# Weighted sums of two heads beside every score step, in place of four heads beside every second

**Profile.** How to read it: one execution, slowest core, us unless ns; L and a number is a source line. 1 busy time by engine, 2 the same in 40 slices (tenths; PEclk the granted TensorE clock), 3 DMA queues, 4 the chain that set the end, 5 groups by cost and what they waited for, 6 DMA issues and landing times. The chain is left out here.

```text
span 1072.4 us, 20850 instructions
## 1 busy us (share of the span) xinstructions
PE 807.4 (75%) x6984; PEld 501.4 (47%) x6984; DVE 713.5 (67%) x1613; ACT 472.6 (44%) x980; POOL 386.0 (36%) x614
## 2 busy tenths in 40 slices
PE   0665668988888888764988765698888988638993
PEld 0542335655555555433654433454455554325662
DVE  7768365686686686544788864287878799744442
ACT  1112324655655654441222212465666655424552
POOL 9301423244454442230444441112324423315562
PEclk9886768899999988666999986878788777659997
DMA  7000242312312301001000002943234440000000
GB/s 214 1 0 1 98 87 33 65 30 37 65 35 30 63 25 40 2 1 40 1 2 0 0 1 95 147 76 57 52 59 75 76 51 2 1 1 5 34 29 34
DMA packets 65191, 44.59 MB, mean 42 GB/s; under 512 B 10240, under 2 KB 63808, under 8 KB 65120
## 3 DMA queue, kind: packets, MB, share of 16 engines
q1 hardware_dynamic: 65120, 43.68, 20.5%
HBM read 30.05 MB, written 13.43 MB: 41 GB/s over the span
## 5 line engine op out<-in xcount | busy, mean ns | idle before, releaser
L419 PE MATMUL at<-qs,ks 114*82 114x164 f16 (+1 forms) x1024 | 165.9, 270 | 34.5 <-ACT pr L583 14.2
L437 PE MATMUL at<-pr,vp 82*32 82x164 f32 x2048 | 146.6, 366 | 10.0 <-ACT pr L586 9.9
L419 PEld LDWEIGHTS at<-qs,ks 114*82 114x82 f16 (+1 forms) x1024 | 103.7, 134 | 105.3 <-DVE pr L724 30.1
L701 DVE TENSOR_REDUCE mx<-at 82x3 f32<-82x492 f32 (+1 forms) x192 | 112.9, 605 | 46.6 <-PE at L382 45.1
L724 DVE TENSOR_SCALAR pr<-at 82x328 f32<-82x328 f32 x256 | 112.4, 488 | 44.3 <-PE at L419 43.7
L1236 POOL TENSOR_TENSOR hl<-hid,hh 128x328 f16<-128x328 f32 x112 | 91.8, 819 | 115.6 <-DVE hh L1160 115.6
L583 ACT ACTIVATE pr<-at 82x328 f32<-82x328 f32 x256 | 105.8, 436 | 61.3 <-PE at L419 58.3
L841 POOL TENSOR_TENSOR ol<-on,oh 128x164 f16<-128x164 f32 x64 | 31.9, 498 | 211.9 <-ACT oh L618 211.9
L586 ACT ACTIVATE pr<-pr 82x1312 f32<-82x1312 f32 x64 | 82.9, 1295 | 35.1 <-DVE pr L724 35.0
L382 PE MATMUL at<-ks,qs 112*82 112x164 f16 x512 | 76.0, 257 | 17.9 <-DVE mx L701 17.7
L335 POOL TENSOR_TENSOR qkl<-qc,qkh 128x328 f16<-128x328 f32 x56 | 45.2, 808 | 94.6 <-ACT qkh L575 94.2
(11 more groups left out here) (239 smaller groups left out, 1532.9 us busy)
## 6 DMA issues: line engine op xcount, KB each, us to landing
qs<-bounce SPq DMA_DIRECT2D x112, 82.0 KB, 3.2
ks<-bounce SPq DMA_DIRECT2D x112, 82.0 KB, 4.0
bounce<-qkh SPq DMA_DIRECT2D x32, 164.0 KB, 2.3
bounce<-qkl SPq DMA_DIRECT2D x32, 164.0 KB, 2.7
out<-ot SPq DMA_DIRECT2D x8, 328.0 KB
tx<-in_txt SPq DMA_DIRECT2D x4, 512.0 KB, 6.6
raw_w<-in_L_ffn_w SPq DMA_DIRECT2D x2, 1024.0 KB, 7.0
xs<-in_x SPq DMA_DIRECT2D x3, 576.0 KB, 7.0
```

The source lines that it names most:

```text
L419: m = pe.matmul(expb[g % ER][0:SH, kt * S:(kt + 1) * S], ks[par][0:KX, c * JJ + jj, bb * S + kt * SH:bb * S + (kt + 1) * SH], qs[par][hh][ ...
L437: m = pe.matmul(avb[c][32 * jj:32 * jj + 32, hh * S:(hh + 1) * S], vp[par][:, bb, kt, c * JJ + jj, hh, :], pr[:, t % PR, jj, kt * S:(kt + ...
L701: v.tensor_reduce(mx[:, bb, qt, 8 * hh + p0:8 * hh + p0 + n], maxb[u % 2][0:SH, 0:n * S].rearrange("p (h k) -> p h k", h=n), AX.X, ALU.max ...
```

**Timings so far.**

- time, median of 3 runs: 1073.24 us (1072.33 to 1078.49)
- profiled execution: its own time / its span: 1074.44 / 1072.4 us
- mean granted TensorE clock: 0.84
- busy: TensorE, VectorE, ScalarE, GpSimd: 75%, 67%, 44%, 36%
- weighted sums L437: matmul instructions, busy, mean of one: 2048, 146.6 us, 366 ns
- scores L419: matmul instructions, busy, idle before: 1024, 165.9 us, 34.5 us
- idle of TensorE before L437: 10.0 us
- first layer's attention, 250 to 350 us: TensorE / VectorE / ScalarE busy, clock: 84.45 / 72.17 / 56.91 us, 1.00
- second layer's attention, 700 to 800 us: the same: 86.42 / 81.04 / 62.54 us, 0.81

**Task.**

```python
# layer 0 (x = layernorm(h); q and k are normalised per head)
logits = jnp.einsum('bhsd,bhtd->bhst', q, k) / (math.sqrt(Dh) * T)
att = jax.nn.softmax(logits, axis=-1)
out = jnp.einsum('bhst,bhtd->bhsd', att, v)
# layer 1
scores = jnp.clip(jnp.einsum('bhqd,bhkd->bhqk', Q, K) * scale, -10.0, 10.0)
attn = jax.nn.softmax(scores, axis=-1)
out = jnp.einsum('bhqk,bhkd->bhqd', attn, V)
```

**Patch.** Each call of `weighted` now does two of the four heads, at every step, in place of four heads at every second step. The last matmul of a group so comes one step later (`q == 3`), and the copies of the far halves move one step on; the normalisation stays at its step.

```diff
                     def weighted(i, t, q, par):
                         bb, c, hh = t // 4, t // 2 % 2, t % 2
-                        if q % 2:
-                            return
-                        kt = q // 2
+                        kt, j0 = q // 2, q % 2 * (JJ // 2)
...
-                        for jj in range(JJ):
+                        for jj in range(j0, j0 + JJ // 2):
                             m = pe.matmul(avb[c][32 * jj:32 * jj + 32, hh * S:(hh + 1) * S], vp[par][:, bb, kt, c * JJ + jj, hh, :],
...
-                        if kt == 1:
+                        if q == 3:
                             m.then_inc(s["av"], 1)
...
                             exponentials(i, g)
-                            if not first and g == 3 + LAG:
+                            if not first and g == 4 + LAG:
                                 far_halves(l, 3)
-                            if g in (11 + LAG, 19 + LAG, 27 + LAG):
-                                far_halves(i, (g - 11 - LAG) // 8)
+                            if g in (12 + LAG, 20 + LAG, 28 + LAG):
+                                far_halves(i, (g - 12 - LAG) // 8)
```

**Predicted.** The prediction took TensorE to hold both attention stages, busy 84 to 88%, with VectorE nearly as full in the second layer. It summed 1073 + 58 (pairs) + 17 (far copies) = 1148 us, range 1105 to 1190.

**After the run.** Change in run time: +10.4%.

| | before | after |
|---|---|---|
| time, median | 1073.84 us | 1186.36 us (1183.43 to 1187.97) |
| ratio, 95% interval | | 1.1036 (1.1011 to 1.1060) |
| profiled execution: time / span | 1074.44 / 1072.4 us | 1187.89 / 1185.8 us |
| first to last score matmul, first layer | 159.9 to 471.8: 311.9 us | 158.5 to 501.6: 343.1 us |
| first to last score matmul, second layer | 682.5 to 928.8: 246.3 us | 710.9 to 1042.7: 331.8 us |

The kernel is 10.4% slower. All of it lies in the two attention stages: 31 us in the first layer, 85 us in the second; the rest of the execution is some 3 us shorter.

What follows compares the result with a forecast made beforehand.

Steps and rivals of the forecast that it cites:

- +58 us for the pairs: Both attention stages: 256 old groups at 0.34 us extra each give about 87 us; TensorE's idle time absorbs perhaps a third.
- +17 us for the copies of the far halves: Second layer: copies moved behind the same step's 1.28 us exponential make VectorE wait, 62 us in all, mostly hidden.
- The wait of VectorE for the exponential and the far copies: Second layer: VectorE, going straight from clamp to normalisation, waits for 1.28 + 0.66 us on ScalarE, 32 times, 62 us.
- the four score banks ahead and VectorE's 15% idle time hide most: +17 us: Second layer: of VectorE's 62 us of waiting, score banks ahead and idle time hide most, leaving +17 us.
- its first two heads alone already span 0.35 us: Weighted sums: two heads span 0.35 of four heads' 0.49 us, so halving a group hardly shortens it.
- The estimate of 0.27 to 0.33 us from a pair's start to the next matmul: Weighted sums: a pair holds TensorE for 0.27 to 0.33 us, where a group of four holds it 0.41 us.
- 0.10 us for entering the strips: Weighted sums follow scores after 0.24 us, scores follow maxima after 0.14; the 0.10 us difference is paid twice as often.
- a third is absorbed at an unchanged mean clock of 0.84: Attention stages: about 87 us for pairs at mean clock 0.84; TensorE's idle 12 to 16% takes perhaps a third, leaving +58 us.
- the strongest way to the other side: Pairs fill steps evenly, strips cost half a group, 34.5 and 10.0 us of waits mostly vanish: about 1043 us; faster 0.04.

**Why the prediction was right on the side, and short on the size.**

The prediction was slower, 1148 us between 1105 and 1190; 1186.36 us were measured, +112 us where +75 were forecast. Slower was right, and both mechanisms it named are there, but their sizes were nearly the wrong way round: +58 us for the pairs (two heads at every step) and +17 us for the copies of the far halves, which moved one step later. The pairs alone (far copies at their old steps) cost 3.0%, about 33 us; the later far copies alone (groups of four) cost 5.5%, about 59 us; both together 10.4%. By stage, the first layer grew by 31 us and the second by 85 us. That the time lies inside the range, 4 us from its end, is in part luck: errors in the terms offset each other.

**Main cause.** In the second layer the far copies of a bank came to stand on ScalarE behind the 1.3 us exponential of four heads, while VectorE's normalisation, which needs them, stayed at its step. With only that move taken back, in both layers, the kernel with pairs took 1105.47 us in place of 1186.36, and its second layer 249.3 us in place of 331.8; its first layer differs by 5 us only. That is shown. How the price arises is read from the traces: with the same matmuls, TensorE was busy 302.04 us of a 332 us stage with late copies, and 231.89 of 251 us with early ones. So 70 of the 81 us are slower matmuls and 11 us are idle time. The granted clock was 0.73 and 0.98, and in the stretches at 1.2 GHz TensorE is busy without a gap (16.50 of 16.50 us, VectorE 10.46), so it sets the pace there. With groups of four the same move cost this stage 51 us, and 38 of them were idle time.

**The wait of VectorE for the exponential and the far copies was forecast at 62 us and measured at 62.0 us, 32 times. What failed is the step "the four score banks ahead and VectorE's 15% idle time hide most: +17 us".** With the late copies alone, TensorE waited 39.9 us for clamps, and the clock was 0.74. In the changed kernel TensorE stands in a tile of the second layer for over a microsecond behind such a normalisation (1.24 and 0.48 us, at 904 to 906.5 us), and then runs at 1.2 GHz for some 17 of the tile's 41 us, where a step takes 1.12 us. The waits themselves are small, 14.9 us in the stage for clamps; the slow stretches behind them are not. Moving three of four normalisations two steps on took VectorE's waits from 62.0 to 17.8 us and brought only 8 to 12 us (1177.86 us, ratio 1.0920): TensorE then stood at another place (0.89 and 0.90 us) and the clock stayed at 0.74. So the late copies are shown as the cause, but not that the price runs through these waits of VectorE alone.

**The cost of a pair was too low.** The step "its first two heads alone already span 0.35 us" misread a timeline of TensorE that was cut in the middle of a group: the four instructions ahead of the cut are the first passes of all four heads, not both passes of two. The estimate of 0.27 to 0.33 us from a pair's start to the next matmul became 0.40 us, the same as four heads' 0.41. Together with the 0.10 us for entering the strips, which were right, an old group costs 2 x (0.40 + 0.10) - (0.41 + 0.10) = 0.49 us more, not 0.29. With two of the four heads left out of every second group the time did not change (ratio 0.9997, 0.9974 to 1.0019). The Trainium skill, "TensorE: Matmul & The Clock Gate", section "The mechanism", says that matmuls in different tiles of the array overlap and that each further one adds only some 4 ns to the span. This trace agrees in kind: a group took 0.47 us with two heads and 0.49 with four, some 10 ns for each further head. The Trainium skill, "TensorEngine Tiling (Array Packing)", section "Key Properties", says: "Changing tiling mode (not just tile) drains the TensorE". The entry fits that: here scores follow maxima after 0.14 us and weighted sums follow scores after 0.24 us; no run tried it by itself.

**Two errors offset each other.** With 0.49 us the pairs' term would have been larger still (256 x 0.49 = 125 us at full clock), yet pairs alone cost 33 us. The failed step is that a third is absorbed at an unchanged mean clock of 0.84. In the second layer with the pairs alone TensorE's waits are 0.7 us at most from 719 to 960 us, where the kernel before had waits of 0.9 to 1.5 us in each tile, and its clock is 0.98 in place of 0.78: the stage grew by 3 us only. As the strongest way to the other side the prediction had named that pairs fill the steps evenly and that TensorE's waits mostly vanish; that part came true. In the first layer, where the clock stayed at 0.89 to 0.90, TensorE's busy time grew by 53.5 us with the whole change, of which 23.5 us were taken out of its idle time.

**The interaction.** Pairs are cheap where the clock rises with them, and late copies hold it down: with early copies the pairs cost the second layer 3 us (clock 0.78 and 0.98), with late copies 35 us (296.7 to 331.8 us, clock 0.74 and 0.73). So the two cost some 19 us more together than apart (111 against 33 + 59). No run changed the clock alone, so that it is the clock is argued from these rows and not shown. Extra matmuls that nobody reads raised it from 0.73 to 0.84 and cost 5 to 8 us where their own time is some 38 us (an estimate from score matmuls in the trace before, 0.075 us each), which fits, but they brought no time back, and a forecast in which waits and work set the time and the clock only goes with them missed that run by 0.2 us. Which of a tile's waits brings the clock down, and for how long it stays there, stays open: one late copy of four gave waits of 1.3 us, only short slow stretches, and 11 to 15 us, while in the changed kernel a wait of 1.34 us at 850.24 us was followed by no slow stretch until 862 us.

**What to carry to other kernels.**

When small matmuls share the array in strips, count groups and not heads: here splitting a group of four heads into two pairs doubled its time on TensorE (0.41 us to twice 0.40). When a dependency is moved by one step, read each engine's own order at the new step: what used to be next to nothing ahead of it may now be a long instruction, here an exponential of 1.3 us. And price a change at the clock that it will run at: added work can be nearly free where it removes TensorE's waits (3 us in the second layer), and new waits can come with a price of many times their length (11 us of idle time beside 70 us of slower matmuls).

**What the runs showed of the hardware.**

With pairs and early copies, where TensorE's waits inside the second layer were 0.7 us at most, the granted clock was 1.00 from 719 to 960 us. With one of four copies late, four waits of 1.34 or 1.35 us (up to 786.79, 822.12, 858.41 and 893.75 us) were each followed by a clock of 0.50, at once or within 1.3 us, and 1.00 was back a few matmul groups later; a wait of 0.90 us (up to 926.02) was not. That a single wait so short can be followed by the lower clock was not expected. Its length alone does not decide: in the changed kernel the clock stayed at 1.00 for 11 us behind a wait of 1.34 us (up to 850.24), and with the extra matmuls it stayed at 1.00 from 800 to 864 us across a wait of 1.94 us (up to 838.55).
